# A second load of x, one subtraction over two PSUM banks, other banks and load order in the setup, and new instruction orders in a block with attention and FP4 feed-forward

### What is the reference?

```python
# x: 8 x 512 x 256; c: 8 x 256; feed-forward width 704
mod = (silu(c) @ wmod).reshape(8, 6, 1, 256)
sa, ca, ga, sb, cb, gb = (mod[:, i] for i in range(6))
ga, gb = (sign(g) * maximum(abs(g), 0.25) for g in (ga, gb))
h = layernorm(x) * (1 + ca) + sa
q, k, v = heads(h @ w_qkv.T + b_qkv)               # 16 heads of 16
q = softmax(q, axis=-1) * 16**-0.5
k = softmax(k, axis=-2)                            # over the tokens
x = x + ga * ((q @ (k.T @ v)) @ w_proj.T + b_proj)
h = layernorm(x) * (1 + cb) + sb
def fp4_linear(x, w):                              # blocks of 16, 8 magnitudes, a scale for each block
    return quant_dequant(x) @ quant_dequant(w).T
h = silu(fp4_linear(h, w_gate)) * fp4_linear(h, w_up)
x = x + gb * fp4_linear(h, w_down)
```

### What was edited?

- x is loaded twice for each element: into `x_in` for the normalization, and straight into `x_res`, where GpSimd adds the projected bias row in place. The load of the next `x_in` waits only for the normalization.
- `h_low` does the low part of all five full chunks in one subtraction over the two banks of `ps_t`, after both copies; the rest rows are a second call. The waits of `down` and `after_hidden` follow.
- In the setup the attention weights are turned in banks 2 and 3 in place of four; the gate rows are loaded right behind x, the second part before the rest of `wmod`; the modulation rows are stored through `store_rows` later in the queue; `keep_busy` runs 18 and 2 matmuls in place of 40 and 6.
- The orders of all engines are new, and the loop body starts at another point, so that it covers elements 1 to 4 in place of 1 to 3.

The diff, cut to its core (the orders of the loop, of the rest of the setup and of the end are left out):

```diff
+        turned_ps = ps_t[:, :, :].rearrange("p a n -> p (a n)")
...
             def next_x(a):
-                sp.wait_ge(xres_done, a)
-                step_on(sp, sp_passed)
                 sp.wait_ge(n1_done, 2 * a)
                 step_on(sp, sp_passed)
                 load_x(a)
+
+            def next_res(a):
+                reuse(sp, x2_done, 2 * a)
+                step_on(sp, sp_passed)
+                sp.dma_start(x_res[:, :, :], x_tiles[a] if isinstance(a, int)
+                             else x_tiles[bass.ds(a, 1)].rearrange("b p t d -> (b p) t d")).then_inc(res_loaded, 16)
...
+            def store_rows():
+                sp.wait_ge(mod_sb, 2)
+                sp.wait_ge(gates_made, 3)
+                sp.wait_ge(rows_made, 2)
+                sp.dma_start(rows_dram, rows[:, :, :].rearrange("b r d -> b (r d)")).then_inc(rows_stored, 16)
...
             load_x(0)
+            load_gate_up(0)
...
             sp.dma_start(w_rows[:, :, :], w_qkv.rearrange("(r p) k -> p r k", p=P)).then_inc(wqkv_loaded, 16)
-            load_gate_up(0)
+            load_gate_up(1)
...
-            load_gate_up(1)
             load_gate_up(2)
...
-            with sp.Fori(1, B - 4) as b:
+            with sp.Fori(1, B - 3) as b:
                 step(b)
...
             def residual(a):
-                pool.wait_ge(x_loaded, 16 * (a + 1))
+                pool.wait_ge(res_loaded, 16 * (a + 1))
                 pool.wait_ge(rep_loaded, 16 * (a + 1))
-                reuse(pool, x2_done, 2 * a)
-                pool.tensor_tensor(x_res[:, :, :], x_in[:, :, :],
+                pool.tensor_tensor(x_res[:, :, :], x_res[:, :, :],
                                    rep[:, 1:2, :].to_broadcast([P, T, D]), ALU.add).then_inc(xres_done, 1)
...
-                act.activation(flat(dst[:, :, :]), weight_banks[i], ACT.Copy).then_inc(wt_hi, 1)
+                act.activation(flat(dst[:, :, :]), weight_banks[2 + i % 2], ACT.Copy).then_inc(wt_hi, 1)
...
             def h_low(b, t, i):
-                dve.wait_ge(hqT_hi[i], T * b + t + 1)
                 reuse(dve, d_ps, T * b + t - 1)
-                c0, c1 = (0, 4) if i == 0 else (4, FULL)
-                ins = dve.tensor_tensor(flat(hqT_l[:, t % 2, c0:c1, :]), ps_t[:, i, 0:(c1 - c0) * P],
-                                        flat(hqT_h[:, t % 2, c0:c1, :]), ALU.subtract)
-                if i:
-                    ins = dve.tensor_tensor(hqT_h[0:REST, t % 2, FULL, :], ps_t[REST:P, i, P:2 * P],
+                dve.wait_ge(hqT_hi[1], T * b + t + 1)
+                if i == 0:
+                    dve.wait_ge(hqT_hi[0], T * b + t + 1)
+                    ins = dve.tensor_tensor(flat(hqT_l[:, t % 2, :, :]), turned_ps[:, 0:FULL * P],
+                                            flat(hqT_h[:, t % 2, 0:FULL, :]), ALU.subtract)
+                else:
+                    ins = dve.tensor_tensor(hqT_h[0:REST, t % 2, FULL, :], turned_ps[REST:P, FULL * P:FC * P],
                                             hqT_h[REST:P, t % 2, FULL, :], ALU.subtract)
                 ins.then_inc(hqT_done[i], 1)
...
-                    if c_ in (0, 4):
-                        pe.wait_ge(hqT_done[c_ // 4], T * b + t + 1)
+                    if c_ in (0, FULL):
+                        pe.wait_ge(hqT_done[c_ // FULL], T * b + t + 1)
...
             pe.wait_ge(ident_made, 2)
-            keep_busy(40)
+            keep_busy(18)
             mod_columns()
+            turn_weight(0)
             turn_input(0, 0)
-            turn_weight(0)
             after_mod_columns()
             turn_input(0, 1)
             turn_weight(1)
+            after_weight(0)
             turn_weight(2)
-            after_input(0, 0)
-            keep_busy(6)
+            keep_busy(2)
+            pe.wait_ge(wt_lo, 1)
+            queries(0, 0)
             mod_rows(0)
-            after_input(1, 0)
             mod_rows(1)
```

More of the change, by code:

```diff
@@ L312, in next_rep @@
                 step_on(sp, sp_passed)
+                if isinstance(a, int) and a == 0:
+                    sp.wait_ge(rows_stored, 16)
                 load_rep(a)
@@ L317, in next_gb @@
                 step_on(sp, sp_passed)
+                if isinstance(b, int) and b == 0:
+                    sp.wait_ge(rows_stored, 16)
                 load_gb(b)
+            def store_rows():
[3 more added lines that the diff above has]
+                sp.dma_start(rows_dram, rows[:, :, :].rearrange("b r d -> b (r d)")).then_inc(rows_stored, 16)
             def store(b, t):
@@ L545, in _ @@
             w_scaled(0)
-            modulation_gates()
-            q_sub(0, 0)
             w_dequant_scale(0)
             w_scaled(1)
-            w_dequant_scale(1)
-            residual(0)
+            q_sub(0, 0)
             w_dequant(0)
-            q_sub(0, 1)
             q_norm(0, 0)
             w_scaled(2)
+            w_dequant_scale(1)
+            modulation_gates()
+            power1(1)
+            q_sub(0, 1)
+            w_dequant(1)
             w_dequant_scale(2)
-            power1(1)
             q_norm(0, 1)
-            w_dequant(1)
+            residual(0)
+            w_scaled(3)
+            w_dequant(2)
             power2(0, 0)
-            w_scaled(3)
+            w_dequant_scale(3)
+            power2(0, 1)
             modulate(0, 0)
-            power2(0, 1)
-            w_dequant(2)
             modulate(0, 1)
+            q_sub(1, 0)
             x_dequant(0, 0)
-            residual(1)
-            q_sub(1, 0)
-            w_dequant_scale(3)
+            power1(2)
             q_sub(1, 1)
+            q_norm(1, 0)
             w_dequant(3)
-            q_norm(1, 0)
-            power1(2)
             q_norm(1, 1)
             x_dequant(0, 1)
+            residual(1)
             h_scaled(0, 0)
-            h_dequant(0, 0)
             h_scaled(0, 1)
             power2(1, 0)
+            h_dequant(0, 0)
+            power2(1, 1)
             h_dequant(0, 1)
@@ L596, in _ @@
[L596 to L599, removed]
+            finish(0, 1)
+            x_dequant(1, 1)
+            q_norm(2, 1)
+            finish(0, 2)
+            finish(0, 3)
+            residual(2)
             h_scaled(1, 0)
-            h_scaled(1, 1)
             h_dequant(1, 0)
[L603 to L619, removed]
-            def step(b):
-                m, a, n, far = b + 1, b + 2, b + 3, b + 4
+            def step(b):
+                m, a, n = b + 1, b + 2, b + 3
+                h_scaled(b, 1)
+                h_dequant(b, 1)
+                power1(a)
+                h_scaled(b, 2)
+                h_dequant(b, 2)
+                h_scaled(b, 3)
+                power2(m, 0)
+                h_dequant(b, 3)
+                modulate(m, 0)
+                finish(b, 0)
+                power2(m, 1)
+                finish(b, 1)
+                finish(b, 2)
+                x_dequant(m, 0)
+                modulate(m, 1)
+                q_sub(a, 0)
+                finish(b, 3)
@@ L623, in step @@
                 q_sub(a, 1)
+                x_dequant(m, 1)
+                q_norm(a, 0)
+                residual(a)
                 h_scaled(m, 0)
-                finish(b, 3)
+                q_norm(a, 1)
                 h_dequant(m, 0)
[L627 to L648, removed]
+            with pool.Fori(1, B - 3) as b:
                 step(b)
-            finish(B - 4, 3)
-            q_sub(B - 2, 1)
@@ L899, in _ @@
             k_exp(0, 1)
+            mod_rows(1)
+            w_high(3)
+            variance_1(1)
             k_tokens(0, 0)
             k_tokens(0, 1)
-            w_magnitude(1)
+            gu_high(0)
+            gu_high(1)
+            q_exp(0, 1)
             gram_scaled(0)
-            gu_high(0)
             q_turned(0, 0)
-            q_exp(0, 1)
-            variance_1(1)
-            w_magnitude(2)
             norm_1(1, 0)
             norm_1(1, 1)
+            w_magnitude(2)
+            attention_input(1, 0)
+            q_turned(0, 1)
+            attention_high(1, 0)
+            gu_high(2)
+            attention_input(1, 1)
+            attention_high(1, 1)
             variance_2(0, 0)
[L912 to L915, removed]
+            w_magnitude(3)
+            variance_2(0, 1)
             norm_2(0, 0)
[L917 to L921, removed]
+            gu_high(3)
+            k_exp(1, 0)
             norm_2(0, 1)
-            k_exp(1, 0)
-            w_magnitude(3)
+            gu_high(4)
+            k_exp(1, 1)
+            k_tokens(1, 0)
             x_sixfold(0, 0)
-            k_exp(1, 1)
-            gu_high(3)
-            k_tokens(1, 0)
             k_tokens(1, 1)
             x_magnitude(0, 0)
+            q_exp(1, 0)
+            x_sixfold(0, 1)
+            variance_1(2)
+            copy_x2(0)
             gram_scaled(1)
+            gu_high(5)
             x_high(0, 0)
-            gu_high(4)
-            gu_high(5)
-            x_sixfold(0, 1)
-            q_exp(1, 0)
+            x_magnitude(0, 1)
```

(359 more changed lines are left out.)

790 lines of the change are left out of this document (235 added, 555 removed).

### What did one profiled run look like?

The page is one execution under the profiler, slowest core; times in us unless marked ns, Lnnn a source line. Parts: engine busy times, 40 slices in busy tenths (PEclk is TensorE's granted clock), DMA queues, the critical chain, the costliest instruction groups (busy, mean ns, idle before and its releaser), DMA issues.

```text
span 433.3 us, 7505 instructions
## 1 busy us (share of the span) xinstructions
PE 398.2 (92%) x2386; PEld 346.7 (80%) x2386; DVE 357.7 (83%) x694; ACT 261.8 (60%) x510; POOL 272.3 (63%) x260
## 2 busy tenths in 40 slices
PE   8886779998999999999999999999999899868985
PEld 8756558787988988889878898889888788757875
DVE  1268879899989998999789987998889978874893
ACT  3324674788467843878567856885587747542351
POOL 3067885757576657656666757667757666643573
PEclk9998989999999999999999999999999999986999
DMA  8803002000130011100220022001300121000011
GB/s 226 279 3 97 3 2 83 27 2 4 47 81 6 0 63 48 38 2 1 88 73 0 0 85 73 0 0 33 113 0 2 34 89 37 2 0 13 2 48 50
DMA packets 17340, 18.96 MB, mean 44 GB/s; under 512 B 3728, under 2 KB 15512, under 8 KB 17312
## 3 DMA queue, kind: packets, MB, share of 16 engines
q1 hardware_dynamic: 17312, 18.61, 13.9%
HBM read 14.37 MB, written 4.24 MB: 43 GB/s over the span
## 4 chain that ended last, share of the span: by engine, by line
PE 36%; DVE 20%; POOL 17%; issue 16%; ACT 6%; DMA 3%; DVEq 0%; POOLq 0%; SPq 0%; ACTq 0%
PE ps_t L1832 5%; PE ps_o L1911 4%; DVE ffn L1325 4%; PE ps_gu L1838 3%; DMA x_in<-in_L_attn_x 3%; PE ps_gu L1840 3%; PE ps_gu L1839 3%; POOL hq L482 3%; PE ps_o L1998 3%; POOL x_res L442 3%; DVE hqT_l L1332 2%; PE ps_d L1952 2%; POOL ffn L476 2%; DVE h_pad L1307 2%; PE ps_o L1838 2%
## 5 line engine op out<-in xcount | busy, mean ns | idle before, releaser
L482 POOL TENSOR_TENSOR hq<-ffn,hamax 128x704 f32<-128x704 f32 x32 | 45.4, 1421 | 57.3 <-DVE ffn L1325 57.3
L1838 PE MATMUL ps_gu<-wgu_h,xT_h 128*128 128x512 f32 (+1 forms) x192 | 77.4, 403 | 1.1 <-DVE xT_l L1299 1.0
L1840 PE MATMUL ps_gu<-wgu_h,xT_l 128*128 128x512 f32 (+1 forms) x192 | 72.9, 380 | 0.0
L1839 PE MATMUL ps_gu<-wgu_l,xT_h 128*128 128x512 f32 (+1 forms) x192 | 72.8, 379 | 0.0
L1325 DVE SCALAR_TENSOR_TENSOR ffn<-ffn 128x704 f32<-128x704 f32 x64 | 57.5, 902 | 2.5 <-ACT ffn L819 1.4
L1952 PE MATMUL ps_d<-wd_h,hqT_h 128*128 128x256 f32 x192 | 56.8, 296 | 0.6 <-DVE down_g L1343 0.6
L476 POOL TENSOR_TENSOR ffn<-h_pad,hinv 128x704 f32<-128x704 f32 x32 | 45.1, 1409 | 6.5 <-ACT hinv L800 6.4
L1954 PE MATMUL ps_d<-wd_l,hqT_h 128*128 128x256 f32 x160 | 44.7, 279 | 0.0
L1955 PE MATMUL ps_d<-wd_h,hqT_l 128*128 128x256 f32 x160 | 44.6, 279 | 0.0
L1838 PEld LDWEIGHTS ps_gu<-wgu_h,xT_h 128*128 128x128 f32 x192 | 36.7, 191 | 8.4 <-issue 1.7
L825 ACT ACTIVATE hqT_h<-ps_t 128x256 fp32r<-128x256 f32 (+1 forms) x64 | 30.4, 485 | 19.9 <-PE ps_t L1832 19.5
(11 more groups left out here) (177 smaller groups left out, 1100.5 us busy)
## 6 DMA issues: line engine op xcount, KB each, us to landing
x_in<-in_L_attn_x SPq DMA_DIRECT2D x8, 512.0 KB, 3.5
rep<-mod_rows SPq DMA_DIRECT2D x8, 512.0 KB, 4.0
out<-late SPq DMA_DIRECT2D x32, 128.0 KB, 3.0
late<-in_L_wmod SPq DMA_DIRECT2D x1, 1024.0 KB, 8.6
rep_gb<-mod_rows SPq DMA_DIRECT2D x8, 128.0 KB, 3.2
w_rows<-in_L_attn_w_qkv SPq DMA_DIRECT2D x1, 768.0 KB, 5.7
wd_rows<-in_L_ffn_w_down SPq DMA_DIRECT2D x1, 704.0 KB, 8.8
late<-in_L_wmod SPq DMA_DIRECT2D x1, 512.0 KB, 5.2
```

Source lines behind the costliest of these rows:

```text
L482: pool.tensor_tensor(blocks(hq[:, t % 2, 0:F]), blocks(ffn[:, t % 2, Y, :]), per_block(hamax[:, t % 2, :]), ALU.mult).then_inc(h_hq, 1)
L1838: pe.matmul(dst, lh, rh, start=(i == 0), stop=False)
L1839: pe.matmul(dst, lh, rl, start=False, stop=False)
L1840: last = pe.matmul(dst, ll, rh, start=False, stop=(i == n - 1))
```

### How fast was the old version?

| what | value |
|---|---|
| time, median of 3 runs | 436.13 us (434.91 to 437.2) |
| profiled execution, its time | 435.15 us |
| profiled execution, its span | 433.3 us |
| TensorE busy | 398.2 us, 92% |
| VectorE busy | 357.7 us, 83% |
| GpSimd busy | 272.3 us, 63% |
| ScalarE busy | 261.8 us, 60% |
| DMA moved | 18.96 MB, mean 44 GB/s |

### What did the forecast say?

The prediction took TensorE to bound the kernel, busy 49.46 of 50 us in the loop. Loop 0.5, setup 6.7 and end 2 us sum to 9.2 us won, so 427 us, range 416 to 437.

### Did it help?

New time over old: 1.0236, so slower.

The changed kernel is slower: 445.4 us (median of four runs, 443.02 to 447.56) against 435.52 us of the kernel before, ratio 1.0236 with a 95% interval of 1.0181 to 1.029. The forecast was 427 us.

A forecast was written before the change was run, and what follows sets the result against it.

The forecast's parts named there:

- the loop: Main loop: at most 3 us to win in TensorE's gaps; a full TensorE hides the load of x; 0.5 us won.
- The setup: Start to 40 us: fewer filler matmuls win 3.5 and 1.2 us, the new order 2; together 6.7 us.
- the first weights of the modulation: Setup: landed some 4 us before the fillers end; with 18 fillers the products start near 10 us, 3.5 us won.
- The end: From 365 to 400 us: TensorE busy 27.68 of 35 us; a new order waiting for the same chains may give 2 us.
- The rival that the prediction named: Two-bank subtraction: each of 32 tiles makes TensorE wait 0.485 us more, 15.5 us lost, time 442 us; slower given 0.15.

### Why was the prediction wrong?

**Main cause.** The change took the load of `x_in` off the residual sum, but placed it in the loop's DMA queue behind the modulation rows and two stores, and the rows wait for the modulation of the same iteration. In the traced iteration the buffer was free at 190.3 us, the load was issued at 213.30 and VectorE began the statistics of x at 219.47, after 4.93 us of waiting. The product with silu stands behind these statistics in VectorE's new order, and TensorE waited up to 4.1 us for it, in each of the loop's four iterations and once ahead of the loop, 18.4 us in all. With this one issue moved to the head of the loop's queue, and nothing else, the kernel took 428.79 us in place of 445.4; with the load ahead of the loop moved too, 422.42 us. VectorE stood at the statistics while the product with silu, behind them, had had its last input since 215.94 us. The Trainium skill, "TensorE: Matmul & The Clock Gate", section "Architectural detail: the array is 16× 32×32, not 1× 128×128", says that VectorE's and ScalarE's queues are strictly first in, first out. The trace agrees for VectorE: no instruction passed the 4.93 us wait.

**The step that failed** is the loop: the prediction said that a TensorE already full hides the load of x, so that 0.5 us would be won. It looked at the condition that the diff took away from the load and not at what now stood ahead of it in the same queue, nor at what now stood behind its consumer on VectorE. An iteration went from 46.01 to 50.50 us, 18 us over four. The kernel before had waited only 1.06 us for a load issued just as late: its VectorE did a product first, and its load landed after 3.3 us in place of 6.1, with no second load beside it. Both orders were in the whole diff.

**The setup** was forecast to win 6.7 us by about 40 us. At the first products of the keys of element 0 TensorE was 5.3 us ahead, with some more tiles turned:

```profile
39.12 3.62 PE L1877 MATMUL ps_o<-expk_tok,norm 128*128 128x256 f32 x16
```

```profile
33.80 3.72 PE L1751 MATMUL ps_o<-expk_tok,norm 128*128 128x256 f32 x16
```

At the attention output behind them it was 3.8 us ahead (44.39 against 48.21). So the forecast was near for its own stretch, or a little high; that 9.5 us were won at the first product with silu comes from the stretch between, for which it had no term. The single terms did not come as put. The prediction had the first weights of the modulation there some 4 us before the fillers ended; by its own rows they landed at 7.67 us (2.47 + 5.2), 6.3 before 13.94. In the kernel after they landed at 9.7 us, and the products that read them began at 11.04 and not near 10, because TensorE waited 3.41 us for c times its sigmoid, whose tanh had moved behind a normalization on ScalarE (10.58 us). They took 3.00 us where they had taken 1.85, at a granted clock of 0.83 over the first 20 us (1.00 before).

**The end** was put at 2 us, for the stretch from 365 to 400 us. From the first product with silu of the seventh element, ahead of that stretch, to the end of the span the kernel before took 79.9 us (from 353.40), the changed one 77.1 (from 368.16): 2.8 us won, a little more than forecast. With both loads of x early it was 74.6 us.

**The sum** of 427 us was thus that of a kernel without the new wait. With the wait gone the rest of the change is worth 13 us (422.42 against 435.42), a little more than the 9.2 forecast. In the profiled spans that gain lies ahead of the first product with silu (9.2 us) and behind the first one of the sixth element (4.5 us); between them, where the loop runs, 229.6 us became 230.7. So the change won nothing in the loop, where 0.5 us were forecast; what the forecast missed is what the loop could lose.

**The rival that the prediction named**, that the subtraction over two banks makes TensorE wait for both copies, was not the cause; that it gave 442 us, near the 445.4 measured, is chance. With the subtraction made bank by bank again, and nothing else, the kernel still took 442.68 us, and with the load of `x_in` moved as well the two forms took 428.54 and 428.79 us. The saved subtraction is worth 2.4 us of VectorE's time (357.5 us busy with the bank-by-bank form, 355.1 without), and none of the kernel's that these runs can tell from noise.

**The second load of x** has a share. With the load of `x_res` moved to the head of the loop's queue and that of `x_in` left in its place, the kernel took 438.45 us and an iteration 48.21 in place of 50.50. The median landing of `x_in` went from 5.6 to 4.8 us, VectorE's wait in the traced iteration from 4.93 to 3.59, and in the loop GpSimd no longer waited for `x_res`; how the 2.3 us divide between the two waits is not shown. The Trainium skill, "DMA: Bandwidth & Descriptors", section "Issuing engines are not separate DMA queues", says that DMAs from all issuing engines interleave on the same 16 DMA engines; no run here shows that for several engines, as SyncE issues every load. The landings do show that loads of this one queue in flight together take longer each: with the load of `x_in` early in the loop and alone, its median landing was 3.7 us.

**What stays open.** With the statistics of x put behind the second product with silu on VectorE, and the load left late, the kernel took 435.61 us, not the 427 to 431 that the main cause alone would give. In the loop GpSimd waited 12.5 us for `x_res` there, against 6.4 with the load of `x_in` first, and TensorE's waits for what GpSimd and ScalarE make were 3.8 us longer. That points to the late `x_res` for a part of it, but the two edits were not run together, so it is argued and not shown.

### What carries over to other kernels?

A transfer is as early as the last wait ahead of it in its queue, not as its own condition: when a diff takes a condition away, read what stands before the issue in the new queue and what stands behind its consumer in that engine's order. A load whose buffer is free early belongs ahead of issues that wait for late work of the same iteration. A large share of busy time on the bounding engine says what there is to win, not that it will stay fed.

### What did the runs show of the hardware?

TensorE's idle time cost more than its length. Around the wait of 4.13 us for the product with silu (218.22 to 222.35 us) the granted clock fell, and in the stretch from 235 us it was full again (the kernel after; busy us of PE, PEld, DVE, ACT, POOL; PEclk, DMA, GB/s):

```profile
205.00:215.00 10.00, 10.00 (x62) 9.05 (x61) 8.94 (x17) 5.09 (x9) 7.03 (x8) 1.00 0.31 96
215.00:225.00 10.00, 5.82 (x27) 4.56 (x27) 5.25 (x14) 2.76 (x6) 4.99 (x4) 0.92 0.45 127
225.00:235.00 10.00, 10.00 (x51) 8.83 (x50) 8.09 (x12) 5.30 (x12) 4.38 (x5) 0.91 0.00 0
235.00:245.00 10.00, 9.82 (x66) 9.05 (x66) 9.33 (x19) 8.17 (x18) 6.54 (x6) 1.00 0.00 0
```

A clock of 0.91 means that part of the stretch ran at 1.2 GHz, half of full speed. It did not fall each time: the wait of the same kind ahead of the loop left it full.

```profile
115.00:125.00 10.00, 6.79 (x34) 5.49 (x33) 4.50 (x13) 2.36 (x4) 5.97 (x6) 1.00 0.49 164
125.00:135.00 10.00, 10.00 (x54) 8.80 (x54) 8.75 (x12) 5.22 (x10) 4.30 (x4) 1.00 0.00 0
```

Over the whole span the mean clock was 0.962, and the 2334 matmul records took 396.8 us of TensorE's time. With the load of `x_in` moved early both in the loop and ahead of it, and the five waits gone, the clock was 0.992 and the same records took 387.3 us, 9.5 less. In the four executions of each kernel the clock was 0.954 to 0.972 and 0.984 to 0.996.
